# Softmax sums of layers 0 and 3 inverted on GpSimd by a power of minus one, in place of a reciprocal on VectorE

**Trace summary.** How to read it: one execution, slowest core, us unless ns; L and a number is a source line. 1 busy time by engine, 2 the same in 40 slices (tenths; PEclk the granted TensorE clock), 3 DMA queues, 4 the chain that set the end, 5 groups by cost and what they waited for, 6 DMA issues and landing times.

```text
span 1811.7 us, 39040 instructions
## 1 busy us (share of the span) xinstructions
PE 1694.1 (94%) x11024; PEld 1481.7 (82%) x11024; DVE 1462.4 (81%) x5056; ACT 1175.9 (65%) x3244; POOL 975.7 (54%) x1647
## 2 busy tenths in 40 slices
PE   5567999999999999999999999999999999999875
PEld 4445889888888888888888888888888888887763
DVE  4455788888888888888888888888888888888763
ACT  4434678766676678666676677666677677664441
POOL 2243466556655566566655566566655566554331
PEclk6678999999999999999999999999999999999987
DMA  7211111222111112222111112222111112100000
GB/s 212 52 47 45 36 49 48 52 52 52 43 39 39 41 47 51 52 52 52 42 39 41 41 46 52 52 52 52 41 39 41 41 46 52 47 13 7 7 7 12
DMA packets 69736, 82.97 MB, mean 46 GB/s; under 512 B 14784, under 2 KB 44864, under 8 KB 69568
## 3 DMA queue, kind: packets, MB, share of 16 engines
q1 hardware_dynamic: 69120, 81.72, 17.6%
q10 hardware_dynamic: 576, 0.79, 0.2%
HBM read 23.73 MB, written 8.39 MB: 18 GB/s over the span
## 4 chain that ended last, share of the span: by engine, by line
PE 88%; DVE 6%; ACT 2%; issue 2%; SPq 1%; POOL 1%; DMA 1%; DVEq 0%; POOLq 0%; ACTq 0%
PE bk_cm L467 10%; PE bk_cm L545 9%; PE bk_d L458 9%; PE bk_b L458 6%; PE bk_at L451 6%; PE bk_d L652 6%; PE bk_cm L652 6%; PE bk_as L467 5%; PE bk_b L545 5%; PE bk_as L508 4%; PE bk_ct L451 3%; PE bk_ao L526 3%; PE bk_ao L458 3%; PE bk_at L467 3%; PE bk_d L451 2%
## 5 line engine op out<-in xcount | busy, mean ns | idle before, releaser
L1270 POOL TENSOR_SCALAR a_p<-a_p,a_inv 128x256 f32<-128x256 f32 x512 | 283.3, 566 | 178.3 <-DVE a_inv L1032 178.2
L1018 DVE CUSTOM_DVE_ANT_0 a_s<-bk_as,neg 128x256 f32<-128x256 f32 x512 | 196.3, 421 | 135.4 <-PE bk_as L508 112.2
L768 ACT ACTIVATE a_p<-a_s,a_max 128x256 f32<-128x256 f32 x512 | 254.5, 500 | 32.2 <-DVE a_max L1018 23.8
L1270 POOL TENSOR_SCALAR c_p<-c_p,c_inv 128x256 f32<-128x256 f32 x256 | 132.2, 528 | 247.4 <-DVE c_inv L1138 247.4
L451 PE MATMUL bk_at<-ident,a_p 128*128 128x128 f32 x1024 | 159.5, 279 | 14.7 <-ACT a_pT L740 9.6
L740 ACT ACTIVATE a_pT<-bk_at 128x512 f32<-128x512 f32 x256 | 151.7, 592 | 31.3 <-PE bk_at L451 29.0
L1280 POOL TENSOR_SCALAR c_nf<-neg,c_f 128x256 f32<-128x256 f32 x256 | 137.8, 553 | 58.4 <-DVE c_f L1123 58.4
L740 ACT ACTIVATE x3T_h<-bk_cs 128x512 fp32r<-128x512 f32 x32 | 19.1, 598 | 223.0 <-PE bk_cs L451 223.0
L782 ACT ACTIVATE c_p<-c_s,c_nm 128x256 f32<-128x256 f32 x320 | 158.6, 500 | 6.0 <-DVE c_s L1086 6.0
L467 PE MATMUL bk_cm<-c_pT_h,wh_h 128*128 128x256 f32 x512 | 152.4, 298 | 7.2 <-DVE c_hT L1147 7.2
L508 PE MATMUL bk_as<-a_ks,a_qs 96*128 96x256 f32 x512 | 125.0, 327 | 36.3 <-DMA a_ks<-a_kl 13.5
(11 more groups left out here) (203 smaller groups left out, 5516.8 us busy)
## 6 DMA issues: line engine op xcount, KB each, us to landing
a_qs<-a_qh SPq DMA_DIRECT2D x256, 64.0 KB, 2.0
a_ks<-a_kh SPq DMA_DIRECT2D x248, 64.0 KB, 2.0
a_xT<-in_xT_dram SPq DMA_DIRECT2D x32, 256.0 KB, 2.7
a_x<-in_x_dram SPq DMA_DIRECT2D x32, 256.0 KB, 2.9
a_qs<-a_ql SPq DMA_DIRECT2D x128, 64.0 KB, 2.0
out_dram<-c_out SPq DMA_DIRECT2D x32, 256.0 KB, 2.2
a_ks<-a_kl SPq DMA_DIRECT2D x124, 64.0 KB, 2.0
c_hT<-in_a_dram SPq DMA_DIRECT2D x1, 1024.0 KB, 7.1
```

What stands on the lines that cost most here:

```text
L768: last = act.activation(a_p[:, h % 2, m, :], a_s[:, h % 2, m, :], ACT.Exp, bias=a_max[:, h % 2, m:m + 1], scale=-1.0, accum_out=a_sum[:, h ...
L1018: last = dve.tensor_tensor_reduce(a_s[:, h % 2, m, :], bk_as[:, m, :], neg[:, m, :], -SCALE, HUGE, ALU.add, ALU.min, a_max[:, h % 2, m:m + 1])
L1270: last = pool.tensor_scalar(p[:, m, :], p[:, m, :], inv[:, m:m + 1], 1.0, ALU.mult, ALU.mult)
```

**Timings so far.**

| what | value |
|---|---|
| median of three runs | 1811.95 us (1811.08 to 1812.72) |
| the profiled execution's own time | 1813.51 us |
| its span in the trace | 1811.7 us |
| PE busy | 1694.1 us (94%) |
| DVE busy | 1462.4 us (81%) |
| ACT busy | 1175.9 us (65%) |
| POOL busy | 975.7 us (54%) |
| chain that ended last | PE 88%, DVE 6%, ACT 2%, issue 2% |
| DVE RECIPROCAL a_inv (256 times) | 160 ns each |
| DVE RECIPROCAL c_inv, heads of layer 3 (128 times) | 146 ns each |

**Computes.**

```python
x = _layernorm(x + L0(x, adj))   # masked attention, 8 heads of 32
x = _layernorm(x + L1(x, adj))   # deg * (x Wi + b) + adj @ (x Wj)
x = _layernorm(x + L2(x, adj))   # graph attention, 1 head
x = _layernorm(x + L3(x, adj))   # graph attention, 4 heads, then 1 head, then an FFN
# L0, per head:
scores = where(adj == 0, -inf, q @ k.T * scale)
attn = softmax(scores)           # exp(s - max) / sum: the sum is what is inverted
out = attn @ v
# L3, per head h of 4:
e = f1[:, None] + f2[None, :]
e = where(e > 0, e, 0.01 * e); e = where(adj > 0, e, -1e9)
h_out = elu(softmax(e) @ Wh)
```

**Change tried.** The two "normalise" steps of VectorE are dropped. GpSimd waits for ScalarE's sums itself, raises the 128 x 2 sums to the power of minus one, and then divides as before. The numbers in the table are new, but the steps that remain on VectorE keep their order, and so do all steps of the other engines. The reciprocals of layer 2 and of layer 3's last attention stay on VectorE.

```diff
-        ("normalise", 0, None, 34, None, 14, None),
+        ("normalise", 0, None, None, None, 14, None),
...
-        minus_half, eps = sb("minus_half", [P, NC]), sb("eps", [P, NC])
+        minus_half, minus_one, eps = sb("minus_half", [P, NC]), sb("minus_one", [P, NC]), sb("eps", [P, NC])
...
-            def a_normalise(g, h):
-                dve.wait_ge(p_set.sem, p_set.at(g, h))
-                dve.reciprocal(a_inv[:, h % 2], a_sum[:, h % 2]).then_inc(inv_set.sem, 1)
...
-            def c_normalise(g, h):
-                dve.wait_ge(cp_set.sem, cp_set.at(g, h))
-                dve.reciprocal(c_inv[:, h % 2], c_sum[:, h % 2]).then_inc(cinv_set.sem, 1)
...
-            pool.wait_ge(consts_set.sem, 4)
+            pool.memset(minus_one[:], -1.0).then_inc(consts_set.sem, 1)
+            pool.wait_ge(consts_set.sem, 5)
...
             def a_normalise(g, h):
+                pool.wait_ge(p_set.sem, p_set.at(g, h))
+                pool.tensor_tensor(a_inv[:, h % 2], a_sum[:, h % 2], minus_one[:], ALU.pow).then_inc(inv_set.sem, 1)
                 wait_apart(pool, (inv_set, inv_set.at(g, h)))
                 divide(a_p[:, h % 2], a_inv[:, h % 2], pn_set)
...
             def c_normalise(g, h):
+                pool.wait_ge(cp_set.sem, cp_set.at(g, h))
+                pool.tensor_tensor(c_inv[:, h % 2], c_sum[:, h % 2], minus_one[:], ALU.pow).then_inc(cinv_set.sem, 1)
                 wait_apart(pool, (cinv_set, cinv_set.at(g, h)))
                 divide(c_p[:, h % 2], c_inv[:, h % 2], cpn_set)
```

More of the change, by code:

```diff
@@ L53 @@
         ("x", 0, None, None, 11, 1, 0),
-        ("q", 0, 30, 11, 26, None, 2),
-        ("k", 0, 41, 21, 37, None, 3),
+        ("q", 0, 30, 9, 26, None, 2),
+        ("k", 0, 41, 16, 37, None, 3),
         ("v", 0, 43, None, 41, None, None),
-        ("scores", 0, 55, 31, 100, None, None),
-        ("scores", 1, 101, 33, 103, None, None),
-        ("normalise", 0, None, 34, None, 14, None),
-        ("scores", 2, 103, 38, 106, None, None),
-        ("normalise", 1, None, 40, None, 15, None),
+        ("scores", 0, 55, 25, 100, None, None),
+        ("scores", 1, 101, 27, 103, None, None),
+        ("normalise", 0, None, None, None, 14, None),
+        ("scores", 2, 103, 30, 106, None, None),
+        ("normalise", 1, None, None, None, 15, None),
         ("turn", 0, 106, None, 105, None, None),
-        ("scores", 3, 108, 42, 109, None, None),
-        ("normalise", 2, None, 45, None, 17, None),
+        ("scores", 3, 108, 33, 109, None, None),
+        ("normalise", 2, None, None, None, 17, None),
         ("turn", 1, 110, None, 110, None, None),
-        ("scores", 4, 113, 49, 114, None, None),
-        ("normalise", 3, None, 47, None, 19, None),
+        ("scores", 4, 113, 38, 114, None, None),
+        ("normalise", 3, None, None, None, 19, None),
         ("turn", 2, 114, None, 113, None, None),
-        ("scores", 5, 116, 51, 116, None, None),
-        ("normalise", 4, None, 52, None, 22, None),
+        ("scores", 5, 116, 40, 116, None, None),
+        ("normalise", 4, None, None, None, 22, None),
         ("turn", 3, 117, None, 115, None, None),
-        ("scores", 6, 119, 59, 122, None, None),
-        ("normalise", 5, None, 100, None, 102, None),
+        ("scores", 6, 119, 47, 122, None, None),
+        ("normalise", 5, None, None, None, 102, None),
         ("turn", 4, 124, None, 124, None, None),
         ("mix", 0, 120, None, None, 116, 201),
-        ("scores", 7, 123, 102, 127, None, None),
-        ("normalise", 6, None, 108, None, 104, None),
+        ("scores", 7, 123, 101, 127, None, None),
+        ("normalise", 6, None, None, None, 104, None),
         ("turn", 5, 131, None, 128, None, None),
-        ("normalise", 7, None, 112, None, 106, None),
+        ("normalise", 7, None, None, None, 106, None),
         ("turn", 6, 136, None, 131, None, None),
@@ L82 @@
         ("mix", 1, 142, None, None, None, None),
-        ("out", 0, 211, 154, 146, 205, None),
-        ("norm", 0, None, 237, None, None, None),
+        ("out", 0, 211, 142, 146, 205, None),
+        ("norm", 0, None, 229, None, None, None),
     ],
     "b": [
[L87 to L91, removed]
+        ("x", 0, 309, 236, 308, 221, None),
@@ L92 @@
+        ("z", 0, 315, 245, 317, None, None),
+        ("z", 1, 322, 302, 320, None, None),
+        ("near", 0, 335, 312, None, 307, None),
+        ("norm1", 0, None, 315, None, None, None),
         ("x2", 0, None, None, None, None, None),
-        ("f", 0, None, 322, None, 310, None),
-        ("scores", 0, 348, 326, 347, None, None),
-        ("turn", 0, 353, 330, 349, None, None),
+        ("f", 0, None, 317, None, 310, None),
+        ("scores", 0, 348, 321, 347, None, None),
+        ("turn", 0, 353, 324, 349, None, None),
@@ L96 @@
         ("mix", 0, 400, None, 401, None, None),
-        ("out", 0, 404, 341, None, 318, None),
-        ("norm2", 0, None, 356, None, None, None),
+        ("out", 0, 404, 332, None, 318, None),
+        ("norm2", 0, None, 344, None, None, None),
     ],
     "c": [
[L101 to L124, removed]
+        ("x", 0, 421, 400, 418, None, None),
+        ("f", 0, 425, 403, 421, None, None),
@@ new lines @@
+        ("f1", 0, 428, 405, None, 403, None),
+        ("wh", 0, 427, 406, 423, None, None),
+        ("wh", 1, 432, 411, 430, None, None),
+        ("wh", 2, 440, 414, 435, None, None),
+        ("wh", 3, 446, 420, 442, None, None),
+        ("scores", 0, 429, 407, 432, None, None),
+        ("scores", 1, 434, 410, 436, None, None),
+        ("normalise", 0, None, None, None, 408, None),
+        ("scores", 2, 439, 418, 443, None, None),
+        ("normalise", 1, None, None, None, 409, None),
@@ new lines @@
+        ("turn", 0, 444, 419, 438, None, None),
+        ("scores", 3, 450, 422, 450, None, None),
+        ("normalise", 2, None, None, None, 412, None),
+        ("turn", 1, 449, 423, 445, None, None),
+        ("mix", 0, 451, 426, 448, None, None),
+        ("normalise", 3, None, None, None, 413, None),
+        ("turn", 2, 454, 428, 451, None, None),
+        ("mix", 1, 502, 431, 502, None, None),
+        ("turn", 3, 505, 434, 504, None, None),
+        ("mix", 2, 507, 435, 507, None, None),
@@ L125 @@
+        ("mix", 3, 512, 439, 512, None, None),
+        ("join", 0, 518, 446, 519, 500, None),
     ],
     "d": [
-        ("scores", 0, 526, 505, 525, None, None),
-        ("turn", 0, 533, 510, 529, None, None),
-        ("mix", 0, 537, 517, 533, None, None),
+        ("scores", 0, 526, 504, 525, None, None),
+        ("turn", 0, 533, 508, 529, None, None),
+        ("mix", 0, 537, 513, 533, None, None),
         ("x", 0, 545, None, 539, 511, None),
         ("ffn1", 0, 547, None, 544, None, None),
-        ("ffn2", 0, 552, 548, None, 520, None),
@@ L133 @@
-        ("norm3", 0, None, 553, None, 523, None),
-        ("norm4", 0, None, 555, None, None, 504),
+        ("ffn2", 0, 552, 537, None, 520, None),
+        ("norm3", 0, None, 541, None, 523, None),
+        ("norm4", 0, None, 543, None, None, 504),
     ],
@@ L1204, in _ @@
             run(dve, DVE, {
-                ("a", "q"): aq, ("a", "k"): after(ak, masks, fold_b), ("a", "scores"): a_scores_first, ("a", "normalise"): a_normalise,
+                ("a", "q"): aq, ("a", "k"): after(ak, masks, fold_b), ("a", "scores"): a_scores_first,
                 ("a", "out"): a_out, ("a", "norm"): a_norm,
@@ L1208, in _ @@
                 ("b", "turn"): b_turn, ("b", "out"): b_out, ("b", "norm1"): b_norm1, ("b", "norm2"): b_norm2,
-                ("c", "x"): cx, ("c", "f"): cf, ("c", "f1"): c_f1, ("c", "wh"): c_wh, ("c", "scores"): c_scores, ("c", "normalise"): c_normalise,
+                ("c", "x"): cx, ("c", "f"): cf, ("c", "f1"): c_f1, ("c", "wh"): c_wh, ("c", "scores"): c_scores,
                 ("c", "turn"): c_turn, ("c", "mix"): c_mix_, ("c", "join"): c_join, ("d", "scores"): d_scores, ("d", "turn"): d_turn,
```

**Estimate beforehand.** The prediction took TensorE to be the bound, with no wait to give back. Waiting 1.05 us in each of some 28 steady rounds adds 29 us: 1812 + 29 = 1841 us, range 1820 to 1860.

**Outcome.** New time over old: 1.0178, so slower.

The kernel takes 1845.01 us (median of four runs, 1841.68 to 1845.30) against 1812.11 us before: 32.9 us more, a ratio of 1.0178 with a 95% interval of 1.0161 to 1.0194. The execution whose profile is shown was the fastest of the four (1841.68 us, span 1839.9 us), so the two spans differ by 28.2 us only. Executions of one kernel spread by several us: the kernel before took 1809.61 to 1815.87 us in fifteen of them.

A forecast was written before the change was run, and what follows sets the result against it.

The forecast's parts named there:

- TensorE is the bound, and taking reciprocals off VectorE brings nothing: Steady stretch: TensorE is busy 99.98 of 100 us, so removing 12 reciprocals per graph from VectorE gains nothing.
- Most powers fall into idle time, and one stretch has no room: GpSimd, about 60% busy, absorbs most of 8.4 us per graph, except from the masks to head 7's division.
- the other heads keep slack: Heads other than 6 and 7: their divisions still come in time, as the stall itself widens their slack.
- Two powers of 0.70 us with a short handover, 1.5 us in all, end head 7's division 1.5 us later, or 1.0 us if one division speeds up: GpSimd's gapless stretch: head 7's division ends at about 948.3 instead of 946.85, or 947.8 with a 0.9 us division.
- the case it gave for the kernel staying at 1811 us: GpSimd: both divisions take 0.9 us, powers overlap its waits, head 7 ready by 947.2; within 0.2% had chance 0.11.
- TensorE stands 0.7 to 1.3 us, 1.05 us per round, and head 6's small wait lies inside: TensorE at heads 6 and 7: waits 0.7 to 1.3 us per graph, handover included, covering head 6's wait.
- 28 rounds, 29 us, 1841 us: Whole kernel: 1.05 us in each of some 28 steady rounds of 32 adds 29 us to 1812, giving 1841 us.

**Why the prediction was right, and which of its terms were off.**

**The cause, outright.** The kernel went from 1812.11 to 1845.01 us because GpSimd, with a power ahead of each of heads 6 and 7 of layer 0 in a stretch of its list that had no pause, now delivers head 7's divided probabilities too late for TensorE, which had no idle time to spend. TensorE took up head 7 2.17 us after head 6 and now takes it up 3.09 us after it, and a full round of the loop grew from 51.01 to 52.08 us; 27 such rounds are 28.9 of the 32.9 us. With those two heads' powers alone the kernel took 1837.45 us; with those two alone put back as reciprocals it took 1820.08 us; with all twelve powers kept, but head 7's power and division moved ahead of a layer norm's sum and power in GpSimd's order, 1819.23 us.

**TensorE is the bound, and taking reciprocals off VectorE brings nothing.** Right for the full rounds. TensorE was busy 99.98 of 100 us, and a kernel with no inversion on any engine kept the round at 51.00 us against 51.01 us. Over the whole kernel that one took 1807.24 us, so the reciprocals were not quite free: since the full rounds are alike, the 5 us must lie where the streams fill and drain and TensorE does wait, though no trace shows them there. The prediction had no term for these ends.

**Most powers fall into idle time, and one stretch has no room.** Right. A power of 128 x 2 numbers takes 0.70 us against 0.16 us for VectorE's reciprocal, and GpSimd went from 61 to 73 us busy in 100. With ten of twelve powers on GpSimd, its busy time was the same 73 us and the round was 51.04 us. The stretch runs from the masks, which wait for c_f, to head 7's division, and GpSimd worked through it without a pause. That the other heads keep slack was right as well: from 400 to 1600 us TensorE's matmuls waited for GpSimd 23 times in 23 rounds, each time for head 7.

**Two powers of 0.70 us with a short handover, 1.5 us in all, end head 7's division 1.5 us later, or 1.0 us if one division speeds up.** The end was right and the parts were off in opposite directions. Between start of head 6's inversion and end of head 7's division GpSimd had 3.84 us before (943.01 to 946.85) and has 4.94 us now (960.55 to 965.49): 1.10 us more. The two powers and handovers cost 2.16 us, not 1.5: 0.70 + 0.21 and 1.04 + 0.21. Each division waits 0.21 us for the power of its own engine, and one power is held up by VectorE. The divisions give 1.03 us back (the sum is then 1.13, and the small overlaps of the rows make up the rest): both take 0.94 us, where they took 1.45 and 1.46 us, since each now runs between VectorE's passes over c_s and no longer beside one. The prediction counted on that for one of them at most. Both divisions sped up as in the case it gave for the kernel staying at 1811 us, but GpSimd had no wait there that the powers could fill.

The Trainium skill, "GPSIMD Engine Reference", section "2.1 Instruction dispatch", says that completion of a GpSimd instruction does not hold back the next one, and that a dependence between two of them wants a wait on the producer's semaphore, as between engines. The trace shows that wait at 0.20 to 0.21 us each time.

**TensorE stands 0.7 to 1.3 us, 1.05 us per round, and head 6's small wait lies inside.** The round grew from 51.01 to 52.08 us, 1.07 us. On TensorE, head 6's turn came 0.10 us later in the round and head 7's another 0.92 us. Of the 1.02 us, 0.81 us arises between the start of the masks and head 7's turn (5.99 to 6.80 us). The other 0.21 us arises ahead of the masks, which the prediction did not have: the power of head 5, harmless by itself, pushes that head's division into VectorE's pass over c_s, which takes 0.90 in place of 0.68 us and releases GpSimd's masks that much later. The last 0.05 us falls behind head 7's turn. So 1.05 met 1.07 partly by luck: it was the middle of a span, the stretch it was worked out for gave 0.81 us, and a delay it did not know made up the rest. With heads 6 and 7 alone on the power the round was accordingly 51.90 us. That delay of head 5 costs nothing when heads 6 and 7 keep their reciprocals (a round of 51.04 us), since GpSimd ended 0.34 us ahead of TensorE before (946.85 to 947.19), and 0.21 us fit into that.

**28 rounds, 29 us, 1841 us.** There are 27 full rounds, 28.9 us, and the ends (filling and draining) cost more on top: with the powers in the filling and draining rounds alone the kernel took 1816.90 against 1812.30 us, 4.6 us more (3 to 7 us by the 95% interval). Leaving the ends out is the term that put the forecast 4 us low. Which waits within the ends make up the 4.6 us was not separated.

**What to carry to other kernels.**

Before moving a small step to an engine with idle time, follow the list of that engine through every deadline in a round: a mean load of 61% hid one stretch without a pause, and two of twelve small steps there made three quarters of the loss. A small step costs its duration, the handover to its dependent, and where it pushes its neighbours to. Where a deadline is missed, look first at the engine's own order: here a layer norm's power, whose reader could wait, stood ahead of a division that TensorE was waiting for, and swapping the two took back 25.8 of the 32.9 us.

**What had not been expected of the hardware.**

- A power on two numbers per partition took 0.70 us on GpSimd, and its dependent on the same engine started 0.20 to 0.21 us after its end.
- Contention between GpSimd and a VectorE pass of 128 x 512 with two SBUF inputs went by which began first. A pass that began 0.6 us after a pair of divisions took 0.90 us and the pair its 0.94 us; one that began 0.4 us after the pair, ahead of its second half, took its 0.69 us and the pair 1.45 us; and a pair that began 0.1 to 0.2 us into a pass took 1.34 us. A power that began 0.2 us ahead of a pass took 0.70 us, one that began 0.2 us into it 1.04 us. In these rows the later of the two paid each time; no run was made to test that alone.
